# Two-layer cross-attention on eight cores: issues of the block moves shared by SyncE and ScalarE, row sums in three banks, square root and reciprocal, new orders

**Trace summary.** The page is one execution under the profiler, slowest core; times in us unless marked ns, Lnnn a source line. Parts: engine busy times, 40 slices in busy tenths (PEclk is TensorE's granted clock), DMA queues, the critical chain, the costliest instruction groups (busy, mean ns, idle before and its releaser), DMA issues.

```text
span 86.2 us, 1660 instructions; the slowest of 8 cores (82.4 to 86.2 us)
## 1 busy us (share of the span) xinstructions
PE 77.2 (90%) x482; PEld 58.2 (68%) x482; DVE 58.5 (68%) x141; ACT 48.5 (56%) x182; POOL 40.6 (47%) x61
## 2 busy tenths in 40 slices
PE   5999999999899999999999999955999999999400
PEld 5996959798589987469588269941259742699300
DVE  1001584999999989999998999980019514436990
ACT  6012457978549999999897992888042005500000
POOL 4980005541070897479997976488006000004370
PEclk9999999999999999999999999999569999999995
DMA  0999999899940000146355555454554300000033
GB/s 0 307 155 299 312 274 327 295 327 344 116 40 6 0 4 0 37 119 148 84 122 126 132 122 142 120 122 118 124 139 118 76 0 0 8 0 0 22 107 122
DMA packets 5194, 10.59 MB, mean 123 GB/s; under 512 B 1088, under 2 KB 1984, under 8 KB 5184
## 3 DMA queue, kind: packets, MB, share of 16 engines
q1 hardware_dynamic: 5184, 10.47, 46.4%
HBM read 6.01 MB, written 0.52 MB: 76 GB/s over the span
## 4 chain that ended last, share of the span: by engine, by line
PE 41%; SPq 22%; DVE 17%; issue 7%; DMA 4%; POOL 4%; POOLq 1%; ACT 1%; DVEq 0%
SPq L319 22%; PE bank L1042 8%; DMA pt<-blocks 4%; PE bank L852 4%; PE bank L1034 4%; PE bank L839 3%; DVE keys_lo L665 3%; PE bank L895 3%; POOL probs L357 3%; PE bank L1055 2%; PE bank L1008 2%; PE bank L1059 2%; PE bank L1057 2%; PE bank L870 2%; DVE neg_max L697 2%
## 5 line engine op out<-in xcount | busy, mean ns | idle before, releaser
L357 POOL TENSOR_TENSOR probs<-exps,inv_sums 128x512 f32<-128x512 f32 (+1 forms) x32 | 22.1, 718 | 12.4 <-DVE inv_sums L704 12.3
L503 ACT ACTIVATE exps<-bank,neg_max 128x154 f32<-128x154 f32 x64 | 24.4, 415 | 3.2 <-DVE neg_max L697 3.0
L503 ACT ACTIVATION_READ_ACCUMULATOR exps<-bank,neg_max 128x1 f32 x64 | 14.8, 232 | 0.0
L697 DVE TENSOR_REDUCE neg_max<-bank 128x2 f32<-128x308 f32 x32 | 13.8, 460 | 0.2
L579 DVE TENSOR_TENSOR cT_lo<-bank,cT_hi 128x512 fp32r<-128x512 f32 (+1 forms) x10 | 5.5, 580 | 9.7 <-ACT cT_hi L421 9.6
L421 ACT ACTIVATE cT_hi<-bank 128x512 fp32r<-128x512 f32 (+1 forms) x10 | 4.5, 521 | 10.6 <-PE bank L1042 10.6
L995 PE MATMUL bank<-keys_hi,qT_hi 128*128 128x308 f32 x32 | 10.0, 313 | 0.1
L999 PE MATMUL bank<-keys_hi,qT_lo 128*128 128x308 f32 x32 | 9.8, 306 | 0.3 <-DVE qT_lo L579 0.3
L997 PE MATMUL bank<-keys_lo,qT_hi 128*128 128x308 f32 x32 | 9.8, 307 | 0.0
L714 DVE STREAM_TRANSPOSE blocks<-probs 128x640 f32<-128x640 f32 x12 | 9.6, 822 | 0.2 <-POOL probs L357 0.2
L1042 PE MATMUL bank<-pt,v_main 128*64 128x512 f32 (+1 forms) x40 | 9.5, 601 | 0.0
(11 more groups left out here) (102 smaller groups left out, 161.2 us busy)
## 6 DMA issues: line engine op xcount, KB each, us to landing
pt<-blocks SPq DMA_DIRECT2D x48, 80.0 KB, 2.1
pt<-packed_dram SPq DMA_DIRECT2D x4, 512.0 KB, 11.5
wq_raw<-packed_dram SPq DMA_DIRECT2D x2, 512.0 KB, 11.7
wo_raw<-packed_dram SPq DMA_DIRECT2D x2, 512.0 KB, 15.3
blocks<-packed_dram SPq DMA_DIRECT2D x2, 256.0 KB, 5.6
x_cols<-packed_dram SPq DMA_DIRECT2D x2, 256.0 KB, 6.0
out_dram<-yT SPq DMA_DIRECT2D x4, 128.0 KB, 2.0
first<-packed_dram SPq DMA_DIRECT2D x1, 416.0 KB, 3.6
```

The costliest lines, as they stand in the source:

```text
L357: last = pool.tensor_tensor(dst, exps[:, s % RING, :, start:start + width], inv_sums[:, t, :].unsqueeze(2).broadcast_to([P, HG, width]), A ...
L503: last = act.activation(exps[:, s % RING, h, :], bank_of("scores", s, pair)[:, a * J:(a + 1) * J], ACT.Exp, bias=neg_max[:, t, h:h + 1], a ...
L697: dve.tensor_reduce(neg_max[:, t, 2 * pair:2 * pair + 2], two, AX.X, ALU.max, negate=True)\
```

**Old kernel.**

| what | value |
|---|---|
| measured time, median of 3 | 88.31 us (87.83 to 90.18) |
| profiled execution, its time | 88.05 us |
| profiled execution, span of the slowest core (core 4) | 86.2 us, mean granted clock 0.969 |
| spans of the eight cores | 84.2, 84.0, 84.5, 82.4, 86.2, 83.3, 84.7, 83.7 us |
| SyncE's issues (pt<-blocks), median to landing | 48 DMAs, 80 KB each, 2.1 us |
| stores (out_dram<-yT), median to landing | 4 DMAs, 128 KB each, 2.0 us |
| exps on ScalarE, 64 | 415 ns, and 232 ns for each read of the accumulator |

**Computes.**

```python
# B = 4, S = 1024, J = 154 context rows, D = 256
q = x @ Wq; k = ctx @ Wk; v = ctx @ Wv
y = softmax(q @ k.T / 16) @ v + x                      # layer 0, one head of 256

Q, K, V = y @ W_Q, ctx @ W_K, ctx @ W_V                # layer 1, 16 heads of 64
scores = Qh @ Kh.T / 8 + causal_mask
attn = softmax(scores)
out = concat_heads(attn @ Vh) @ W_O
z = y + out
result = (z - mean(z)) / sqrt(var(z) + 1e-5) * gamma + beta    # over the 256 columns
```

**Patch.** Four things are changed at once.

- The 16 DMAs of a group are cut into four pushes of four. A push fills one band of 32 destination partitions. SyncE issues three of them and ScalarE one (push 0 0, push 1 3, push 2 1), on its own queue and inside its own order. Number and size of the DMAs stay.
- The sums of the four row tiles lie in three PSUM banks: tiles 0 and 1 share one as before, tiles 2 and 3 have one each. Moments of a tile wait for the last project of every tile in its bank.
- 1 / sqrt(var + eps) was an add and a power on GpSimd. It is now a square root with bias on ScalarE (deviation; root_table is a first, small square root ahead of it) and a reciprocal on VectorE.
- The orders of all engines and the users of the banks are new. Among other things values_out goes from ScalarE to VectorE, values_tail_out the other way, and some splits of the weights (wq, wo) change engine or place.

```diff
--- before.py
+++ after.py
 SHUFFLED = 3
+MOVES = ((0, 1), (1, 2), (2, 3))
 RANGES = (((0, NT),), ((0, NT),), ((0, NT),), ((0, 2), (2, NT)))
-SUMS = ((0, 1), (2, 3))
+SUMS = ((0, 1), (2,), (3,))
...
 ORDERS = {
     "tensor": """
-        warm, keys0 0, keys0 1, mix 0, mix 1, scores0 0, scores0 3, scores0 2, scores0 1, values0_main,
-        values0_tail, turn0 0, turn0 1, turn0 2, turn0 3, keys 0, keys 1, y 0, y 1, keys 2, keys 3, queries 0,
-        queries 1, scores 0 0, queries 2, scores 1 0, scores 0 1, queries 3, scores 1 1, scores 2 1, scores 2 0,
-        scores 3 0, scores 3 1, scores 4 0, scores 4 1, queries 4, scores 5 1, queries 5, scores 5 0,
-        scores 6 1, values_tail, values 0, scores 7 1, scores 6 0, scores 8 1, scores 7 0, scores 8 0,
-        scores 9 0, queries 6, values 1, queries 7, scores 9 1, scores 10 0, scores 11 0, scores 10 1,
-        scores 11 1, scores 12 0, attend 0 0, keep 0, keep 1, scores 12 1, project 0 3, project 0 2,
-        project 0 1, scores 13 0, project 1 3, scores 14 0, scores 13 1, project 1 0, scores 14 1, project 0 0,
-        scores 15 0, project 1 1, project 1 2, scores 15 1, attend 1 0, turn 12, turn 13, turn 14, project 3 3,
-        project 3 2, project 3 0, project 2 2, project 2 0, project 2 3, turn 15, attend 3 0, attend 3 1,
-        attend 2 0, project 3 1, project 7 0, project 2 1, project 6 1, project 7 1, project 4 1, project 5 0,
-        project 6 0, project 4 0, project 5 1, project 4 2, project 5 3, project 7 2, project 7 3, project 5 2,
-        project 6 2, project 4 3, project 6 3""",
+        warm, keys0 0, keys0 1, mix 0, mix 1, scores0 1, scores0 0, scores0 2, scores0 3, values0_main,
+        values0_tail, turn0 0, turn0 1, turn0 2, turn0 3, keys 1, keys 0, y 0, y 1, keys 3, keys 2, queries 1,
+        queries 0, scores 0 1, queries 2, scores 1 1, scores 0 0, queries 3, scores 2 1, scores 1 0, scores 2 0,
+        scores 3 0, scores 4 0, scores 3 1, scores 4 1, values_tail, scores 5 1, queries 4, scores 5 0,
+        scores 6 1, scores 7 1, queries 5, queries 7, scores 6 0, scores 8 1, scores 7 0, scores 8 0,
+        scores 9 1, values 1, scores 9 0, scores 10 1, values 0, queries 6, scores 10 0, scores 11 1,
+        scores 11 0, scores 12 1, scores 12 0, attend 0 0, keep 0, scores 13 1, scores 14 1, scores 13 0,
+        project 1 0, keep 1, project 1 2, scores 15 1, project 1 1, project 0 1, scores 14 0, scores 15 0,
+        project 0 0, attend 1 0, turn 12, keep 2, turn 13, project 2 0, project 2 2, project 0 2, project 2 3,
+        project 1 3, project 3 1, turn 14, turn 15, project 3 0, attend 3 0, attend 3 1, attend 2 0,
+        project 6 0, project 7 0, project 7 1, project 2 1, project 6 1, project 5 1, project 5 0, project 4 1,
+        project 4 0, project 5 2, project 6 2, project 4 2, project 7 2, project 3 2, project 6 3, project 5 3,
+        project 4 3, project 0 3, project 3 3, project 7 3""",
     "scalar": """
-        keys0_out 0, keys0_out 1, mix_out 1, exp0 0, exp0 3, exp0 1, exp0 2, values0_main_hi, turn0_tail_hi,
-        turn0_main_hi, values0_tail_hi, turn0_tail_again, keys_hi 1, keys_hi 0, y_hi 0, y_hi 1, keys_hi 2,
-        keys_hi 3, queries_hi 0, queries_hi 1, wq_hi 2, queries_hi 2, exp 0 0, exp 1 0, exp 0 1, queries_hi 3,
-        exp 1 1, exp 2 1, exp 2 0, exp 3 1, exp 3 0, wo_hi 2, exp 4 1, queries_hi 5, wo_hi 1, queries_hi 4,
-        wq_hi 3, exp 5 1, exp 4 0, exp 5 0, values_out 0, exp 6 1, exp 6 0, exp 7 1, wo_hi 3, exp 7 0, exp 8 1,
-        queries_hi 6, values_out 1, exp 8 0, exp 9 0, exp 9 1, exp 10 0, exp 10 1, exp 11 0, queries_hi 7,
-        exp 11 1, attend_hi 0 0 0, attend_hi 0 0 1, exp 12 0, exp 12 1, exp 13 0, exp 13 1, exp 14 0, exp 14 1,
-        exp 15 1, exp 15 0, attend_hi 1 0 1, attend_hi 1 0 0, turned_out 14, attend_hi 3 1 0, attend_hi 3 0 1,
-        attend_hi 3 0 0, attend_hi 3 1 1, attend_hi 2 0 0, attend_hi 2 0 1""",
+        keys0_out 1, mix_out 0, exp0 0, exp0 1, exp0 2, exp0 3, values0_main_hi, values0_tail_hi, turn0_main_hi,
+        turn0_tail_hi, turn0_tail_again, keys_hi 1, keys_hi 0, wq_hi 0, y_hi 0, y_hi 1, keys_hi 2, wq_hi 1,
+        queries_hi 1, keys_hi 3, queries_hi 0, wo_hi 1, wo_hi 0, wq_hi 2, queries_hi 2, exp 0 1, exp 1 1,
+        queries_hi 3, exp 0 0, exp 2 1, exp 1 0, exp 2 0, exp 3 1, values_tail_out, exp 3 0, exp 4 1,
+        queries_hi 4, exp 4 0, exp 5 1, exp 5 0, queries_hi 5, exp 6 1, push 0 0, exp 6 0, exp 7 1, exp 7 0,
+        exp 8 1, exp 8 0, queries_hi 7, exp 9 1, exp 9 0, exp 10 1, queries_hi 6, push 1 3, exp 10 0, exp 11 0,
+        exp 11 1, attend_hi 0 0 1, exp 12 0, attend_hi 0 0 0, exp 12 1, exp 13 0, exp 13 1, wo_hi 2, exp 14 1,
+        exp 14 0, exp 15 1, exp 15 0, attend_hi 1 0 0, attend_hi 1 0 1, push 2 1, tail_out 3 1, turned_out 15,
+        attend_hi 3 0 1, attend_hi 3 0 0, root_table, attend_hi 3 1 0, attend_hi 3 1 1, attend_hi 2 0 0,
+        attend_hi 2 0 1, deviation 1, deviation 0, deviation 2, deviation 3""",
     "vector": """
-        mix_out 0, max0 0, max0 3, inverse0 0, max0 2, max0 1, norm0 0, inverse0 1, norm0 1, inverse0 3,
-        inverse0 2, norm0 2, norm0 3, values0_main_lo, turn0_tail_lo, turn0_main_lo, values0_tail_lo, wq_lo 1,
-        y_add 0, y_add 1, keys_lo 1, y_lo 1, keys_lo 2, keys_lo 0, queries_lo 0, keys_lo 3, masked 0 0,
-        queries_lo 1, max 0 0, max 1 0, masked 0 1, max 0 1, queries_lo 2, max 1 1, inverse 0, max 2 1,
-        queries_lo 3, max 2 0, inverse 1, max 3 1, max 3 0, masked 4 1, inverse 2, shuffle 0, max 4 1,
-        inverse 3, shuffle 1, shuffle 2, shuffle 3, masked 4 0, max 5 1, max 4 0, queries_lo 4, max 5 0,
-        max 6 1, inverse 4, queries_lo 5, inverse 5, max 7 1, max 6 0, values_tail_out, masked 8 1, shuffle 4,
-        max 7 0, masked 8 0, inverse 6, max 8 0, max 8 1, max 9 0, inverse 7, shuffle 5, shuffle 6, shuffle 7,
-        inverse 8, queries_lo 6, max 9 1, max 10 0, max 11 0, inverse 9, max 10 1, masked 12 0, max 11 1,
-        shuffle 8, shuffle 9, max 12 0, inverse 10, queries_lo 7, inverse 11, attend_lo 0 0 0, attend_lo 0 0 1,
-        masked 12 1, shuffle 10, max 12 1, shuffle 11, max 13 0, inverse 12, max 13 1, max 14 0, wo_lo 1,
-        max 15 0, inverse 13, max 14 1, max 15 1, inverse 14, attend_lo 1 0 1, inverse 15, turned_out 12,
-        attend_lo 1 0 0, turned_out 13, tail_out 3 0, tail_out 3 1, turned_out 15, attend_lo 3 1 0,
-        attend_lo 3 1 1, attend_lo 3 0 1, attend_lo 3 0 0, attend_lo 2 0 0, attend_lo 2 0 1, moments 0,
-        moments 1, centre 1, centre 0, result 0, result 1, moments 2, moments 3, centre 2, centre 3, result 2,
-        result 3""",
+        keys0_out 0, mix_out 1, max0 1, max0 0, inverse0 0, max0 2, inverse0 1, norm0 0, inverse0 2, max0 3,
+        norm0 1, norm0 2, inverse0 3, norm0 3, values0_main_lo, values0_tail_lo, turn0_main_lo, turn0_tail_lo,
+        y_add 0, keys_lo 1, y_add 1, keys_lo 0, y_lo 1, keys_lo 2, queries_lo 1, keys_lo 3, masked 0 1,
+        queries_lo 0, max 0 1, max 1 1, masked 0 0, max 0 0, queries_lo 2, max 2 1, queries_lo 3, inverse 0,
+        max 1 0, max 2 0, masked 4 0, max 3 1, inverse 1, max 3 0, masked 4 1, inverse 2, shuffle 0, max 4 1,
+        max 4 0, inverse 3, shuffle 1, max 5 1, max 5 0, shuffle 2, inverse 4, max 6 1, queries_lo 4, shuffle 3,
+        queries_lo 5, shuffle 4, inverse 5, masked 8 1, max 6 0, max 7 1, max 7 0, masked 8 0, max 8 1, max 8 0,
+        inverse 6, shuffle 5, inverse 7, max 9 1, max 9 0, shuffle 6, max 10 1, inverse 8, shuffle 7,
+        queries_lo 7, values_out 0, max 10 0, queries_lo 6, max 11 0, inverse 9, masked 12 1, values_out 1,
+        shuffle 8, masked 12 0, max 11 1, max 12 1, inverse 10, max 12 0, shuffle 9, attend_lo 0 0 1,
+        inverse 11, max 13 1, max 13 0, attend_lo 0 0 0, max 14 1, shuffle 10, inverse 12, max 14 0, shuffle 11,
+        max 15 1, inverse 13, inverse 14, max 15 0, wo_hi 3, attend_lo 1 0 0, turned_out 12, inverse 15,
+        attend_lo 1 0 1, tail_out 3 0, turned_out 13, turned_out 14, wo_lo 3, attend_lo 3 0 0, attend_lo 3 1 1,
+        attend_lo 3 1 0, attend_lo 3 0 1, attend_lo 2 0 1, attend_lo 2 0 0, moments 1, moments 0, centre 1,
+        rstd 0, rstd 1, centre 0, moments 2, result 0, centre 2, rstd 2, result 1, result 2, moments 3,
+        centre 3, rstd 3, result 3""",
     "gpsimd": """
-        wq_hi 1, wq_hi 0, wq_lo 0, y_lo 0, wq_lo 2, wo_hi 0, norm 0, norm 1, norm 2, norm 3, wq_lo 3, norm 4,
-        wo_lo 0, norm 5, norm 6, norm 7, wo_lo 3, norm 8, norm 9, wo_lo 2, norm 10, norm 11, norm 12, norm 13,
-        norm 14, norm 15, rstd 0, rstd 1, rstd 2, rstd 3""",
+        wq_lo 0, y_lo 0, wq_lo 1, wq_hi 3, wq_lo 3, wq_lo 2, wo_lo 1, norm 0, norm 1, norm 2, norm 3, norm 4,
+        norm 5, norm 6, norm 7, norm 8, norm 9, wo_lo 0, norm 10, norm 11, norm 12, norm 13, norm 14, wo_lo 2,
+        norm 15""",
     "sync": """
-        move 0, move 1, move 2, store 0, store 1, store 2, store 3""",
```

(97 more changed lines are left out.)

**Outcome.** Faster: a run takes 3.7% less time than it did.

| what | before | after |
|---|---|---|
| measured time, median | 88.31 us (88.04 and 88.4 in the later comparisons) | 84.98 us |
| ratio to the kernel before, 95% interval | | 0.963 (0.952 to 0.974): faster |
| span of the slowest core, profiled | 86.2 us | 82.9 us |
| mean of the eight spans | 84.1 us | 82.3 us |
| attend 1 (group 1) starts, mean of eight cores | 58.3 us | 56.2 us |

A forecast was written before the change was run, and what follows sets the result against it. SyncE's DMA issues were taken to bound the kernel between 35 and 60 us. Gains of 1.9 (wait), 1.5 (clock) and 1.1 (end), 4.5 us, less 1.5 lost, took 88.3 to 85.3 us; 8 in 10 between 82.8 and 87.3.

The forecast's parts named there:

- the late blocks: TensorE idles about 1.9 us before attend 1, waiting for group 1's last DMA from SyncE; sharing issues removes this wait.
- the shared bank at the end: After the last matmul, two tiles' moments, centring and scaling remain; tile 3 alone in its bank saves 1.1 us.
- ScalarE's issues cost 0.6 us each: In the scores stretch, eight DMA issues on ScalarE at 0.6 us take about 4.8 us.
- group 1 lands 4 to 5 us earlier: SyncE needs 7.6 us a group instead of 10.2, so group 1 lands some 4 to 5 us earlier.
- the scores stretch grows by 1.5 us: ScalarE gains 4.8 us of issues and loses about 2.5 of copies, VectorE gets about 1 more: 1.5 us lost.
- the low clock: After TensorE's idle time, attend 1's value matmuls run mostly at the 1.2 GHz level; removing that saves 1.5 us.
- the end gets 1.1 us shorter: From the last matmul's start to the last result's end, 2.5 us expected, 1.1 us less; the store stays.
- The way to a slower kernel: In the scores stretch, issues (4.8 us) and a W_O copy stall offset the moves' gain; another queue wait: 89.3 us.

**Why the prediction was right, and where its terms were off.**

The kernel was forecast at 85.3 us, range 82.8 to 87.3, and took 84.98 us, ratio 0.963 (0.952 to 0.974) to the kernel before. The two mechanisms named, the late blocks and the shared bank at the end, were the ones that acted; several terms were of another size, and two errors partly cancelled.

**The main cause.** TensorE no longer waits for the turned blocks. The last block of group 1 landed 3.4 us earlier in the mean of the eight cores (54.9 instead of 58.3 us). Before, TensorE stood idle 0.9 to 2.3 us for the blocks ahead of the value matmuls of group 1 on seven of the eight cores, and the slowest core, 4, then ran at a granted clock of 0.57 for 4 us, for the most part the 1.2 GHz level. Now at most 0.6 us of such waits is left (ahead of group 2), and on none of the eight cores does a slice show a low clock before the last one, when TensorE is done. Those value matmuls begin at 56.2 instead of 58.3 us in the mean. With every issue put back on SyncE, and nothing else, the kernel took 92.03 us, 4.3% over the kernel before and 7 us over the changed one; TensorE then waited 3.8 to 6.9 us for the blocks.

**But it isn't sharing by itself.** The kernel before with only the issues shared took 91.87 us, 4.2% more than without. Its blocks were never late, but TensorE stood idle for 2.3 to 2.5 us on every core behind ScalarE's first four issues, and on six cores the clock was low for 3.4 us after that. The new orders with the issues on SyncE and the old end took 93.53 us, 1.5 us of which is an unsuited last sequence on VectorE (that is what putting the old sequence back gained where the issues were shared). Sharing plus orders, with the old end (two banks, GpSimd's power, VectorE's old last sequence), took 86.54 us, ratio 0.982 (0.977 to 0.987). So the gain comes from the pair. Sharing brings the blocks when the new orders ask for them, and in those orders ScalarE is 11 instructions of its exps ahead at 36 us, just before its first issues. That this lead is what carries the hole is argued from the counts; the many moves within the orders were not tried one by one, and in the old orders only one place for the issues was. The prediction had the pair right, as it counted both the issues that come to ScalarE and the copies that leave it, but it reasoned as if sharing carried the gain and the orders were a side matter.

**Step: ScalarE's issues cost 0.6 us each.** True of most, low in sum. Their median was 0.61 us over the eight cores, but 10 of the 96 took more than 1 us, the longest 1.76. On core 7 the first four took 3.76 us, the second four 2.5, the third 3.0, so the eight in the scores stretch took 6.3 us where 4.8 had been counted. SyncE needed 7.6 us for its 12 issues of group 1, as forecast, but 9.6 for those of group 2 (57.06 to 66.62 us), two of which took over 1.2 us.

**Step: group 1 lands 4 to 5 us earlier.** Right for the cores of the two pages, a little high for the mean. Its last DMA landed at 59.04 us on core 4 before and at 54.71 on core 7 after, 4.3 us earlier; over all cores it is 3.4. SyncE starts later than before (36.3 against 35.0 us), which takes away a part. It was enough: the blocks now lie there 1.0 to 1.6 us before TensorE comes to them, so the end of the scores holds the value matmuls of group 1, as forecast. Of the 1.9 us of waiting, 0.6 came back ahead of group 2 on the slowest core.

**Step: the scores stretch grows by 1.5 us.** This term failed; hardly any of it appeared. From the first score matmul to the value matmuls of group 1, without the wait for the blocks, it was 34.8 us in the mean before and is 33.7 now. The new order has 5 projects done by then where the old one had 8, and a project takes 0.35 us, so like for like it is 34.8 and 34.7. What was lost is 0.4 us ahead of the scores (the first score matmul starts at 22.5 us instead of 22.2) and 0.2 us of TensorE's time after it, waits and low clock left out. The last matmul starts 0.9 us earlier in the mean.

**The sum, and how much of it is the clock.** On core 4 before, the time from the value matmuls of group 1 to the last matmul was 21.36 us, against 19.71 on core 0, so the low clock cost it 1.65 us (1.5 had been forecast). Between the slowest cores of the two profiled executions, 86.2 - 82.9 = 3.3 us is 1.3 us less waiting for blocks, 1.65 of clock and 0.9 of a shorter end, less 0.6 lost. The forecast had 1.9, 1.5 and 1.1, less 1.5, that is 3.0. That the total came so near is partly luck, as the gains came out 0.7 us smaller and the loss 0.9 us smaller. The clock's share of 1.65 us, moreover, holds for that one execution only. Of the twelve later executions of the kernel before on which ratios rest, six have a core with a mean clock under 0.975 and six have none; their medians are 87.9 and 87.3 us. So a low clock on one or two cores was worth about 0.5 us of the kernel's time, and most of the gain is there without it, 2.5 us: the changed kernel took 84.49 to 85.17 us in three of its four executions.

**Step: the end gets 1.1 us shorter.** Nearly right in sum, 0.9 us in the mean (5.8 to 4.9 us from the last matmul's start to the end of the span; to the end of the last result it is 2.7 us where 2.5 had been forecast), but with the wrong reason for part of it. The old end in the new orders, with VectorE's old sequence, has 5.45 us; so 0.35 us comes with the new orders. Most likely it is the order of the projects, in which 11 follow the last one of tiles 0 and 1 instead of 8, so that VectorE has their results out before the last matmul; this was read from the timelines and not tried alone. Separate banks for tiles 2 and 3, with the sequence on VectorE that goes with them, bring the other 0.55 us: the kernel with banks and power has 4.9 us. Square root and reciprocal bring nothing there, 4.9 us with them and 4.9 without. Their path is 0.3 us shorter, and the reciprocals delay VectorE's last moments by the same 0.3 us.

The table switch for the root is off the path. The timeline of ScalarE after, core 7:

```profile
65.99 0.66 ACT L420 ACTIVATE cT_hi<-bank 128x256 fp32r<-128x256 f32 x2 [1.10 <-PE bank L1063]
66.67 1.28 ACT L533 ACT_TABLE_LOAD   x1
67.96 0.20 ACT L533 ACTIVATE spread<-eps 128x1 f32<-128x1 f32 x1
68.07 0.64 ACT L420 ACTIVATE cT_hi<-bank 128x256 fp32r<-128x256 f32 x2
71.17 1.09 ACT L420 ACTIVATE cT_hi<-bank 128x512 fp32r<-128x512 f32 x2 [2.46 <-PE bank L1063]
```

It delays the next two copies by about 0.5 us, as their matmuls had ended at 67.55 us, but TensorE does not wait for them: its next projects start at 71.06 us. ScalarE has 2.46 us of idle time even after them. The Trainium skill, "ScalarE: Activation LUTs", under "What ACT_TABLE_LOAD costs", gives about 1283 ns for the load, and by it a drain of about 1380 ns comes on top; the load agrees with the 1.28 us here, the drain is not seen: the activation before ends at 66.65 and the next one starts at 67.96 us.

**The way to a slower kernel.** The prediction named a stall of ScalarE at an early copy of W_O, whose load might not have landed. On no core does ScalarE wait for a load now.

**What stays open.** The kernel with the power in place of the root, all else as changed, measured 0.980 (0.972 to 0.988) and the changed one 0.963 (0.952 to 0.974), while their ends are equally long. They were measured at different times, each against executions of the kernel before of its own. The intervals overlap at their edges, and the means of eight cores from the first score matmul to the last project matmul are alike (54.9 us changed, 55.1 with the power, 56.2 before). In the profiled executions the difference lies ahead of that, in the first score matmul, at 22.5 us changed and 23.0 with the power, where the two kernels have the same work. Whether the root has an effect outside the end isn't shown. Nor is it shown why some issues take over 1 us.

**What to carry to other kernels.**

A queue of DMA issues is a resource like an engine: where the chain of waits runs through it for 20 us, count the issues (0.6 us each here) before anything else. Here, sharing them with a computing engine paid only together with an order of that engine that carries the hole; either alone cost 4% or more, so try the two in one change. When sums of several tiles lie in one PSUM bank, the consumer's in-order sequence decides what that costs: with an unsuited one, a wait for one bank held up two results that had long been ready, for 1.5 us.

**What the runs showed of the hardware.**

Issuing a DMA of 80 KB kept an engine's queue for about 0.6 us, on SyncE (median 0.58) and on ScalarE (0.61) alike, and ScalarE began no computation meanwhile. Some issues took longer. In the changed kernel, over eight cores, 10 of ScalarE's 96 took more than 1 us (longest 1.76), and 14 of SyncE's 288 (longest 2.04). But in the kernel before, where SyncE issued alone, 16 of its 384 took more than 1 us too (longest 1.83), and with the issues shared in the old orders none of ScalarE's 96 took over 0.87. So it isn't shown that issues from two engines slow each other.

The Trainium skill, "DMA: Bandwidth & Descriptors", under "Issuing engines are not separate DMA queues", says that starting DMAs from several engines saves only the sequencer's time to start them, which is usually small beside the DMA. The traces agree on what is saved, but not that it is small: 48 issues filled SyncE from 35.0 to 66.8 us, with a median of 2.1 us to landing for each.

TensorE's granted clock fell to the 1.2 GHz level behind waits, for 3.4 us at a time (once 6.8), whatever was waited for. With all issues on SyncE it fell on all eight cores, behind waits for the blocks. With the issues shared in the old orders it fell on six, behind 2.3 to 2.5 us of waiting for exps. In the kernel before it fell on core 4 alone, after 1.9 us of idle time, and in the changed kernel on none before TensorE was done. But core 6 before was idle for 2.3 us without a drop, and so were two cores with the issues shared in the old orders, for 2.3 and 2.4 us; idle time in one place does not tell it alone.
